# TensorE's order in an attention step: value matmuls in two pairs of heads, between the exponent and score matmuls

### What does this kernel compute?

```python
def _L2_attn_ref(x, Wq, Wk, Wv):
    NUM_HEADS = 16
    N, S, D = x.shape
    H = NUM_HEADS
    hd = D // H
    q = (x @ Wq.T).reshape(N, S, H, hd).transpose(0, 2, 1, 3)
    k = (x @ Wk.T).reshape(N, S, H, hd).transpose(0, 2, 1, 3)
    v = (x @ Wv.T).reshape(N, S, H, hd).transpose(0, 2, 1, 3)
    energy = jnp.einsum('nhqd,nhkd->nhqk', q, k)
    attn = jax.nn.softmax(energy / jnp.sqrt(jnp.float32(hd)), axis=3)
    out = jnp.einsum('nhql,nhld->nhqd', attn, v)
    return out.transpose(0, 2, 1, 3).reshape(N, S, D)
```

### What does the change do?

Each call of `score_tile` now issues one of the two score matmuls, and each call of `weigh` the value matmuls of two of the four heads. A step is: exponent, score matmul, two heads' values (four records), exponent, the other score matmul, the other two heads' values (four records).

```diff
-                def score_tile(u, i):
+                def score_tile(u, i, s):
...
-                    if n >= 2:
+                    if n >= 2 and s == 1:
                         pe.wait_ge(S["at_max"], n - 1)
-                    for s in (1, 0):
-                        j = 2 * jj + s
-                        mm = pe.matmul(bank[2 * (i % 2) + s][:, :],
-                                       stack(QS[p], j, g, 48)[:, qt * 128:(qt + 1) * 128],
-                                       stack(KS[p], j, g, 48), start=True, stop=True)
-                    mm.then_inc(S["at_s"], 1)
+                    j = 2 * jj + s
+                    mm = pe.matmul(bank[2 * (i % 2) + s][:, :], stack(QS[p], j, g, 48)[:, qt * 128:(qt + 1) * 128],
+                                   stack(KS[p], j, g, 48), start=True, stop=True)
+                    if s == 0:
+                        mm.then_inc(S["at_s"], 1)
...
-                def weigh(u, kt, half):
+                def weigh(u, kt, half, pair):
...
-                    if kt == 0 and half == 0:
+                    if kt == 0 and half == 0 and pair == 0:
...
                     pe.wait_ge(S["at_p"], 16 * u + 4 * kt + 4)
-                    for j in range(4):
+                    for j in (2 * pair, 2 * pair + 1):
                         c = (kt * NH + 4 * g + j) * VW
                         mm = pe.matmul(bank[6][32 * j:32 * j + 32, q0:q0 + L // 2], VA[p][:, c:c + 32],
                                        PT[kt % 2][j][:, q0:q0 + L // 2], start=(kt == 0 and half == 0),
                                        stop=(kt == NT - 1 and half == 1))
-                    mm.then_inc(S["at_pv"], 1)
+                    if pair:
+                        mm.then_inc(S["at_pv"], 1)
...
                     for i in range(8):
+                        behind = (u, i // 2 - 1, i % 2) if i >= 2 else (u - 1, 3, i) if v else None
                         exp_tile(u, 2 * i)
                         if v + 2 < 2 * NG:
-                            score_tile(u + 2, i)
+                            score_tile(u + 2, i, 1)
+                        if behind:
+                            weigh(*behind, 0)
                         exp_tile(u, 2 * i + 1)
-                        if i >= 2:
-                            weigh(u, i // 2 - 1, i % 2)
-                        elif v:
-                            weigh(u - 1, 3, i)
+                        if v + 2 < 2 * NG:
+                            score_tile(u + 2, i, 0)
+                        if behind:
+                            weigh(*behind, 1)
...
                 for half in range(2):
-                    weigh(u0 + 2 * NG - 1, 3, half)
+                    for pair in range(2):
+                        weigh(u0 + 2 * NG - 1, 3, half, pair)
```

More of the change, by code:

```diff
@@ L514, in l2_attn @@
                 for i in range(8):
-                    score_tile(u0, i)
+                    score_tile(u0, i, 1)
+                    score_tile(u0, i, 0)
                 for i in range(8):
-                    score_tile(u0 + 1, i)
+                    score_tile(u0 + 1, i, 1)
+                    score_tile(u0 + 1, i, 0)
                     if i == 1:
```

### What did one profiled run look like?

The page is one execution under the profiler, slowest core; times in us unless marked ns, Lnnn a source line. Parts: engine busy times, 40 slices in busy tenths (PEclk is TensorE's granted clock), DMA queues, the critical chain, the costliest instruction groups (busy, mean ns, idle before and its releaser), DMA issues.

```text
span 867.7 us, 9651 instructions
## 1 busy us (share of the span) xinstructions
PE 613.4 (71%) x3484; PEld 322.6 (37%) x3484; DVE 530.0 (61%) x1079; ACT 316.9 (37%) x537; POOL 251.6 (29%) x359
## 2 busy tenths in 40 slices
PE   5640261599989999998576014328998999999954
PEld 3420240022224656655344014201222256665642
DVE  4479931888925566764655994238887245345563
ACT  2433032078875322221124302303887642222211
POOL 4546324011103462232422653401111011123242
PEclk8785666589999999999877657655999699999987
DMA  8100007400001000000000000751000000000000
GB/s 331 45 0 0 0 7 92 47 2 3 2 2 50 0 1 1 1 1 0 1 25 1 0 0 0 65 71 13 3 2 2 2 1 1 0 1 1 2 0 25
DMA packets 10268, 17.34 MB, mean 20 GB/s; under 512 B 3260, under 2 KB 7196, under 8 KB 9708
## 3 DMA queue, kind: packets, MB, share of 16 engines
q1 hardware_dynamic: 8492, 14.35, 7.3%
q0 software_dynamic: 1728, 2.37, 2.5%
HBM read 9.07 MB, written 1.05 MB: 12 GB/s over the span
## 4 chain that ended last, share of the span: by engine, by line
PE 56%; DVE 25%; ACT 5%; DMA 5%; issue 4%; POOL 4%; SPq 2%; POOLq 0%; DVEq 0%
PE two L568 12%; PE bank L589 9%; PE bank L497 7%; PE bank L568 6%; PE bank L479 6%; DVE mx L1400 5%; DVE tmp L1165 4%; DMA QS<-tmp 4%; PE bank L314 3%; DVE st L1175 3%; DVE tmp L1162 2%; DVE xT L1170 2%; PE two L308 2%; PE two L454 2%; ACT tmp L836 2%
## 5 line engine op out<-in xcount | busy, mean ns | idle before, releaser
L1400 DVE TENSOR_REDUCE mx<-two 128x2 f32<-128x1024 f32 x128 | 150.3, 1216 | 62.8 <-PE two L454 62.3
L836 ACT ACTIVATE tmp<-bank 128x512 f32<-128x512 f32 x256 | 141.1, 596 | 117.5 <-PE bank L479 116.3
L454 PE MATMUL two<-KS,QS 48*128 48x512 bf16 x256 | 78.3, 456 | 63.5 <-DMA QS<-tmp 48.7
L568 PE MATMUL two<-xF,gu 128*128 128x512 f32 x256 | 115.4, 593 | 0.0
L479 PE MATMUL bank<-QS,KS 51*128 51x512 bf16 x256 | 90.5, 415 | 11.8 <-ACT tmp L836 10.1
L589 PEld LDWEIGHTS bank<-dn,tmp 128*128 128x128 f32 (+1 forms) x768 | 90.4, 191 | 16.3 <-issue 15.4
L589 PE MATMUL bank<-dn,tmp 128*128 128x128 f32 (+1 forms) x768 | 91.2, 275 | 1.5 <-issue 1.5
L497 PE MATMUL bank<-tmp,VA 128*32 128x256 f32 x1024 | 87.0, 415 | 0.6 <-ACT tmp L836 0.5
L859 ACT ACTIVATE tmp<-two 128x512 f32<-128x512 f32 x64 | 38.1, 597 | 127.3 <-PE two L568 126.2
L907 POOL TENSOR_TENSOR Y<-tmp,Y 128x512 f32<-128x512 f32 x28 | 38.8, 1385 | 153.1 <-DVE tmp L1165 153.1
L1165 DVE TENSOR_TENSOR tmp<-tmp,two 128x512 f32<-128x512 f32 x65 | 43.6, 684 | 50.4 <-ACT tmp L859 49.7
(11 more groups left out here) (280 smaller groups left out, 919.6 us busy)
## 6 DMA issues: line engine op xcount, KB each, us to landing
QS<-tmp SPq DMA_DIRECT2D x48, 64.0 KB
gu<-in_gu SPq DMA_DIRECT2D x2, 1376.0 KB, 14.8
KS<-tmp POOLq DMA_DIRECT2D x36, 64.0 KB, 7.5
dn<-in_dn SPq DMA_DIRECT2D x1, 1536.0 KB, 17.0
wb<-in_wb SPq DMA_DIRECT2D x1, 1344.0 KB, 10.5
tmp<-in_xf SPq DMA_DIRECT2D x4, 256.0 KB, 4.1
out<-Y SPq DMA_DIRECT2D x4, 256.0 KB, 2.0
KS<-tmp SPq DMA_DIRECT2D x12, 64.0 KB
```

The lines of the kernel that those rows point to most:

```text
L454: mm = pe.matmul(bank[2 * (i % 2) + s][:, :], stack(QS[p], j, g, 48)[:, qt * 128:(qt + 1) * 128], stack(KS[p], j, g, 48), start=True, stop ...
L568: mm = pe.matmul(bank[2 * (n % 3) + s][0:cn, :], gu[:, s, e, c0:c0 + cn], xF[p][:, 1:1 + L], start=True, stop=True)
L836: act.activation(PT[(i // 4) % 2][i % 4], bank[4 + i % 2][:, :], ACT.Exp, scale=float(HD) ** -0.5).then_inc(S["at_p"], 1)
L1400: dve.reduce_max(dst, two[i % 2][:, :, :], AX.X).then_inc(S["at_max"], 1)
```

### How fast was the old version?

| | us |
|---|---|
| median of 3 runs | 878.27 (877.88 to 881.38) |
| the profiled execution: its own time | 869.6 |
| its span in the profile | 867.7 |
| TensorE busy | 613.4 (71%) |
| VectorE busy | 530.0 (61%) |
| ScalarE busy | 316.9 (37%) |
| TensorE, 160 to 172 us: busy, granted clock | 6.63, 0.50 |
| TensorE, 172 to 200 us: busy, granted clock | 26.56, 0.85 |
| TensorE, 230 to 262 us: busy, granted clock | 27.83, 1.00 |

### Faster or slower?

The kernel now needs 6.7% more time.

| | before | after |
|---|---|---|
| median, us | 879.83 (877.88 to 881.55, 4 runs) | 938.65 (937.61 to 940.26, 4 runs) |
| span of the profiled execution, us | 867.7 | 937.1 |
| TensorE busy, us | 613.4 | 681.5 |
| exponent of the first step to copy of the last outputs, first pair, us | 172.03 to 268.36 = 96.3 | 176.06 to 307.04 = 131.0 |
| the same, second pair, us | 594.15 to 694.8 = 100.7 | 631.65 to 761.9 = 130.3 |

The ratio of after to before is 1.0671, 95% interval 1.0638 to 1.0704; ratios here leave out the runs in the chip's slower state, medians are of all runs. The profiled executions differ by more (937.1 - 867.7 = 69.4 us) than the medians (58.8 us); the profiled execution of before was one of the quicker ones of that kernel. Of the 69.4 us, 34.7 lie in the first pair's attention loop and 29.6 in the second's.

A forecast was written before the change was run, and what follows sets the result against it. TensorE was taken to replace VectorE as the limit in the attention stages, with nearly all added time on the path; +4.7 us a unit over 16 units gave +75 us, hence 950 us, range 922 to 968.

The forecast's parts named there:

- the overlap would be halved: Value matmuls: two heads fill two of four column groups, so a two-head call lasts about as long as a four-head one.
- A half step of 0.88 us, a step of 1.76: TensorE in the attention stages: 0.30 + 0.58 us a half step, 1.76 us a step, against 1.11 before.
- The possible saving from a shorter call with half the heads: Value calls: if a two-head call takes 0.50 us for 0.58, 20 us of the added time vanish.
- TensorE becomes the limit: Attention stages: at 1.76 us a step TensorE replaces VectorE, whose row maxima take 1.22 us a step, as the limit.
- A stall of about 0.9 us a unit: Between units: the next values wait for ScalarE's output copy and exponent 3, about 0.9 us, formerly hidden by the maxima.
- A unit of 15.8 us against 11.1: Eight attention steps 14.1 us, transposes about 0.75, wait about 0.9: +4.7 us a unit, +75 us for 16 units.
- The part at half clock at the start of each pair: Each pair's first unit: its slow-clock part gives back the about 4 us saved by two missing value calls and the wait.
- The rival that value matmuls cost time by their number: Value calls take 0.29 us, a step 1.18, below VectorE's; kernel stays about 880 us; chance within 0.5% 0.03, faster 0.02.

### Why was the prediction right?

The main cause of the slowdown (879.83 to 938.65 us) is that TensorE's value matmuls for two heads take as long as those for four. The four heads write four groups of 32 columns and run side by side, so four records last 0.63 us and eight 0.65 us. The changed order puts an exponent and a score matmul between the first two heads and the last two, and half of the array's columns stand idle in each value call. With the exponent and score matmuls still split but the four heads' values together, the kernel took 877.7 us. A smaller part comes with the order itself: with the changed order, but all four heads and half of the queries in each value call, a unit took 12.8 us at full clock. It is 15.8 us with the change and was 11.4 before, so 3.0 of the 4.4 us are the half-filled columns. The other 1.4 are the second switch in each step and the wait for the copy of the outputs.

- **That the overlap would be halved: right.** The prediction read it from eight records of 0.41 us each within 0.65 us. Doubling the value matmuls, with all four heads in each of the two calls, moved a half step (one exponent, one score matmul, one value call) only from 0.88 to 0.89 us. The Trainium skill, page "TensorE: Matmul & The Clock Gate", section "Measured speedup vs the span model", gives a pack of tiles the length of one matmul and about 4 ns for each further tile. The trace agrees: a call goes from 0.56 us with two heads to 0.57 or 0.58 us with four.
- **A half step of 0.88 us, a step of 1.76: right in size.** Measured 0.88 (0.32 to the values and 0.56 from them on). The possible saving from a shorter call with half the heads was 0.08 us in the prediction; 0.02 came. The prediction names only the halved overlap as the cause, though its sum counts the way to the values, 0.30 us, a second time as well. With all four heads and half of the queries in each call, and as many calls and switches, a half step at full clock took 0.68 us. So of the 0.65 us that the change adds to the fastest step (1.11 to 1.76 us), 0.40 are the half-filled columns, and 0.25 stay with the order: a second switch between exponent and value matmuls in each step, and exponent matmuls that no longer follow each other at 0.23 us.
- **TensorE becomes the limit: right.** VectorE's idle time before its row maxima grew from 62.8 to 109.9 us, all but 1 us of it ended by score matmuls. That VectorE alone had been the limit before is not shown: it was busy 25.46 us of 30, at a unit of 11.4 us whose eight row maxima take 9.8.
- **A stall of about 0.9 us a unit, as the next values wait for the copy of the outputs and exponent 3: right.** It is 1.03 us (1.35 in place of 0.32 from an exponent matmul to the values). With the copy moved behind exponent 3 it shrank to 0.45 us and the kernel took 932.6 us.
- **A unit of 15.8 us against 11.1, so 75 us in 16 units: the first right, the difference too large.** From one copy of the outputs to the next, a unit is 15.8 us after the change and was 11.4 before. The prediction's 11.1 was worked out from 46 records of ScalarE in 30 us, at 17 a unit, and one of the 46 had begun before. The measured lengths give 4.4 us a unit in place of 4.7. The last three units of the first pair, with other work beside them and fewer or no scores, lengthened by 3.3, 4.4 and 3.3 us. In all the first pair's loop grew by 34.7 us in place of 37.5, which is about 6 us less over two pairs. That is the mis-sized term. The forecast of 950 us was 11 us too high.
- **The part at half clock at the start of each pair adds about 4 us, which the two value calls and the stall missing there take off again: roughly right.** From the first exponent to the first copy of the outputs the change added 5.9 us in the first pair and 4.8 in the second, close to the 4.4 of a unit at full clock. In the first pair the full clock came 11.6 us after the first exponent, where it took 8.4 us before.
- **The clock near the end of the second pair: not in the prediction.** The profiled kernel before fell to half clock there, and the changed one did not. Before, by stretch (length, busy time of PE, PEld, DVE, ACT, POOL, granted clock):

```profile
678.00:692.00 14.00, 13.33 (x79) 3.50 (x78) 5.34 (x29) 8.30 (x16) 0.00 (x0) 0.53 0.01 1
```

and after:

```profile
700.00:755.00 55.00, 51.30 (x324) 15.93 (x324) 24.83 (x54) 34.48 (x61) 3.51 (x12) 1.00 0.01 2
```

  The kernel with the four heads' values together fell there too (0.50 from 684 to 700 us). So a part of the loss was given back by the clock: the second pair's loop lengthened by 29.6 us where the first pair's did by 34.7. The prediction had no term for these 5 us. The gap between 69.4 us (the profiled executions) and 58.8 us (the medians) is another matter. It lies in the kernel before, whose profiled execution took 869.6 us and whose 13 runs beside the experiments spread from 865.5 to 881.7 us. About 4 us of it can lie ahead of the first exponent, which came at 172.0 us there and at 171.7 to 177.1 us in the other kernels. No other execution of that kernel was traced, so where the others lose time is open.
- **The rival that value matmuls cost time by their number (about 880 us): wrong**, by the doubled matmuls above.

### What carries over to other kernels?

Matmuls that fill only a part of the array's columns or rows are worth their time only side by side: look in the timeline for how many records start within one record's length before moving anything between them. If they must be spread out, cut the streamed dimension and keep every column group in each call (0.36 us a call here), not the other way round (0.56 us). Each way of spreading has its price: with every column group filled a unit was still 12.8 us at full clock in place of 11.4, and that kernel took 965 to 1,004 us, as it ran at half clock for long. An engine's busy time doesn't show this: TensorE was 28.2 us busy in 30 us in the slower kernel and 28.7 in the quicker.

### What did the runs show of the hardware that was not expected?

- A high busy share did not bring the full clock. In the kernel with four heads and 128 queries in each value call TensorE was busy for 69.62 of 72 us at a granted clock of 0.50 (1.2 GHz), and in the second pair it stayed there from the first exponent (627.2 us) to 742.6 us. It then had the full clock for 7 us and fell back. The changed kernel, with the same order of calls but 256 queries for two heads, rose to 1.00 (2.4 GHz) 10 us after its first exponent of that pair (631.65 to 641.8 us), after this stretch:

```profile
631.00:641.00 10.00, 9.55 (x35) 2.02 (x35) 6.66 (x7) 4.53 (x8) 1.11 (x5) 0.50 0.00 0
```

  In the profiled executions the kernel with 128 queries took 26 us more than the changed one (963.1 and 937.1 us), and its second attention loop alone took 28.5 us more (158.8 and 130.3). Its runs of 1,003.2 and 1,003.8 us had a mean granted clock of 0.706, those of 964.91 and 968.55 us 0.744 and 0.740. What sets the clock there is open.
- At half clock a half step of the changed kernel takes 1.54 us (635.48 to 637.02 us between two value calls), 1.75 times that at full clock, so part of a step doesn't scale with the clock.
